# Edge tiles with a number of destination columns of their own, in a graph network's scatter by one-hot matmuls

## What was changed

Tile t of a group gets TILE_WIDTH[t] columns, from 8 for the first to 14 for the last three, 97 in all instead of 112. The one-hots, the matmuls, the keys (type or block times the width, plus the place) and the fit test go by that width. The preparation multiplies by a tensor of widths and adds in a separate pass. The last group has only four tiles and so no longer writes the columns from 20 on (LAST_COLS); a term added to the last column of targets keeps them out.

```diff
-TILE_WINDOW = 14
 TILE_START = (0, 1, 5, 8, 12, 15, 19, 23)
+TILE_WIDTH = (8, 11, 11, 12, 13, 14, 14, 14)
+LAST_COLS = TILE_START[LAST_TILES - 1] + TILE_WIDTH[LAST_TILES - 1]
+SELECT = RELS * max(TILE_WIDTH)
+KEYS = BLOCKS * max(TILE_WIDTH)
...
-                        keys = slice(c * BANK_BLOCKS * TILE_WINDOW, (c * BANK_BLOCKS + blocks) * TILE_WINDOW)
+                        width = TILE_WIDTH[t]
+                        keys = slice(c * BANK_BLOCKS * width, (c * BANK_BLOCKS + blocks) * width)
                         last = nc.tensor.matmul(
-                            to[:, 0:blocks, TILE_START[t]:TILE_START[t] + TILE_WINDOW], lo_hot[:, t, :],
+                            to[:, 0:blocks, TILE_START[t]:TILE_START[t] + width], lo_hot[:, t, :],
...
-                    nc.tensor.matmul(to[:, :, TILE_START[t]:TILE_START[t] + TILE_WINDOW], gathered[:, s, t, :],
-                                     select[:, n % SELECT_SLOTS, :].rearrange("p (r n) -> p r n", r=RELS),
+                    width = TILE_WIDTH[t]
+                    nc.tensor.matmul(to[:, :, TILE_START[t]:TILE_START[t] + width], gathered[:, s, t, :],
+                                     select[:, n % SELECT_SLOTS, 0:RELS * width].rearrange("p (r n) -> p r n", r=RELS),
...
-            step(*[v.memset(starts[:, t:t + 1], float(TILE_START[t % TILES])) for t in range(PAIR_TILES)])
+            step(*[v.memset(starts[:, t:t + 1], float(TILE_START[t % TILES])) for t in range(PAIR_TILES)],
+                 *[v.memset(widths[:, t:t + 1], float(TILE_WIDTH[t % TILES])) for t in range(PAIR_TILES)])
...
-                 v.scalar_tensor_tensor(raw_type[g, :], raw_type.bitcast(I32)[g, :], float(TILE_WINDOW),
-                                        raw_dst_big[g, :], ALU.mult, ALU.add))
-            v.scalar_tensor_tensor(raw_src[g, :], raw_src.bitcast(I32)[g, :], float(TILE_WINDOW),
-                                   raw_dst_big[g, :], ALU.mult, ALU.add).then_inc(planes_ready, 1)
+                 v.tensor_mul(tiles(raw_type), tiles(raw_type.bitcast(I32)), tile_widths))
+            step(v.tensor_mul(tiles(raw_src), tiles(raw_src.bitcast(I32)), tile_widths),
+                 v.tensor_add(raw_type[g, :], raw_type[g, :], raw_dst_big[g, :]))
+            v.tensor_add(raw_src[g, :], raw_src[g, :], raw_dst_big[g, :]).then_inc(planes_ready, 1)
...
+                 v.tensor_scalar(row_of[:, 4:5], row_of[:, 0:1], float(LAST_COLS), -16384.0, ALU.is_ge, ALU.mult),
...
+            last_target = targets[:, TRIPLES - 1:TRIPLES]
+            step(v.tensor_add(last_target, last_target, row_of[:, 4:5]))
...
-                    v.tensor_scalar(select[:, tile % SELECT_SLOTS, :], iota[:, 0:SELECT], word(n, 1, t),
+                    cols = slice(0, RELS * TILE_WIDTH[t])
+                    v.tensor_scalar(select[:, tile % SELECT_SLOTS, cols], iota[:, cols], word(n, 1, t),
                                     word(n, 0, t), ALU.is_equal, ALU.mult).then_inc(select_made, 1)
...
-                    v.tensor_scalar(key_hot[:, t, :], key_iota[:, :], word(n, 2, t), None, ALU.is_equal)
+                    cols = slice(0, BLOCKS * TILE_WIDTH[t])
+                    v.tensor_scalar(key_hot[:, t, cols], key_iota[:, cols], word(n, 2, t), None, ALU.is_equal)
```

More of the change, by code:

```diff
@@ L37 @@
 HIGH_SLACK = 64
-SELECT = RELS * TILE_WINDOW
+LAST_COLS = TILE_START[LAST_TILES - 1] + TILE_WIDTH[LAST_TILES - 1]
+SELECT = RELS * max(TILE_WIDTH)
 BLOCKS = -(-NODES // P)
@@ L42 @@
 LAST_ROWS = NODES - (BLOCKS - 1) * P
-KEYS = BLOCKS * TILE_WINDOW
+KEYS = BLOCKS * max(TILE_WIDTH)
 COUNT_COLS = BLOCKS * WINDOW
@@ L276, in build @@
         starts = sb("starts", [P, PAIR_TILES])
+        widths = sb("widths", [P, PAIR_TILES])
         base = sb("base", [P, 2])
@@ L286, in build @@
         steps_2 = sb("steps_2", [P, TRIPLES])
-        row_of = sb("row_of", [P, 4])
+        row_of = sb("row_of", [P, 5])
         case = sb("case", [P, 2])
@@ L1209, in _ @@
                  v.tensor_scalar(edge_miss[g, 2:4], edge_miss[g, 2:4], float(LOW_SLACK), None, ALU.subtract))
-            step(v.tensor_scalar(miss[g, 0:PAIR_TILES], miss[g, 0:PAIR_TILES], float(TILE_WINDOW - 1), None, ALU.subtract),
+            step(v.scalar_tensor_tensor(miss[g, 0:PAIR_TILES], miss[g, 0:PAIR_TILES], 1.0, widths[g, :], ALU.add, ALU.subtract),
                  v.tensor_reduce(worst[g, 0:1], edge_miss[g, :], AX.X, ALU.max))
@@ L1224, in _ @@
             dve.wait_ge(type_here, 3 * 16)
+            tile_widths = widths[g, :].rearrange("g (t e) -> g t e", e=1).broadcast_to((PAIRS, PAIR_TILES, P))
             step(v.tensor_scalar(raw_src.bitcast(I32)[g, :], raw_src.bitcast(I32)[g, :], 7, None,
                                  ALU.arith_shift_right),
-                 v.scalar_tensor_tensor(raw_type[g, :], raw_type.bitcast(I32)[g, :], float(TILE_WINDOW),
-                                        raw_dst_big[g, :], ALU.mult, ALU.add))
-            v.scalar_tensor_tensor(raw_src[g, :], raw_src.bitcast(I32)[g, :], float(TILE_WINDOW),
-                                   raw_dst_big[g, :], ALU.mult, ALU.add).then_inc(planes_ready, 1)
+                 v.tensor_mul(tiles(raw_type), tiles(raw_type.bitcast(I32)), tile_widths))
+            step(v.tensor_mul(tiles(raw_src), tiles(raw_src.bitcast(I32)), tile_widths),
+                 v.tensor_add(raw_type[g, :], raw_type[g, :], raw_dst_big[g, :]))
+            v.tensor_add(raw_src[g, :], raw_src[g, :], raw_dst_big[g, :]).then_inc(planes_ready, 1)
             dve.wait_ge(base_spread, 1)
```

## The program it belongs to

```python
# layer 0: 8 relations, rel_emb[r] is 128 x 128
for r in range(num_rels):
    mask = (rel_type == r)[:, None]
    msg = msg + jnp.where(mask, feat[src] @ rel_emb[r], 0)
x = layernorm(x + segment_sum(msg * edge_weight[:, None], dst))
# layer 1
att = sigmoid(x[src] @ W_att[:d] + x[dst] @ W_att[d:] + b_att)
aggregated = segment_sum((x[src] @ W_msg + b_msg) * att, dst)
# then a GRU cell on (aggregated, x), a batch norm, a residual and a layernorm
```

## Where the time went without the edit

| | before |
|---|---|
| median of 3 runs | 2470.46 us (2468.22 to 2476.78) |
| profiled execution, its own time | 2477.46 us |
| its span | 2475.7 us |
| mean granted TensorE clock | 0.931 |
| TensorE matmul busy | 2021.6 us (82%) |
| VectorE busy | 1970.5 us (80%) |
| ScalarE busy | 1187.1 us (48%) |
| GpSimd busy | 1641.6 us (66%) |

### Its profile

How to read it: one execution, slowest core, us unless ns; L and a number is a source line. 1 busy time by engine, 2 the same in 40 slices (tenths; PEclk the granted TensorE clock), 3 DMA queues, 4 the chain that set the end, 5 groups by cost and what they waited for, 6 DMA issues and landing times.

```text
span 2475.7 us, 41895 instructions
## 1 busy us (share of the span) xinstructions
PE 2021.6 (82%) x13511; PEld 1552.1 (63%) x13511; DVE 1970.5 (80%) x6582; ACT 1187.1 (48%) x2424; POOL 1641.6 (66%) x1621
## 2 busy tenths in 40 slices
PE   3766767667777778797698989899899898989996
PEld 3666666656666666666566666666666666655555
DVE  6866667667787878787698989989899898968766
ACT  2322323242434445454364655555555655668645
POOL 4777777777777777777777777777777777700000
PEclk9887888888988999899899999999999999999998
DMA  5433433434344445455355565555656556545401
GB/s 145 131 102 108 115 110 113 115 98 143 106 129 129 130 130 135 137 137 142 110 145 154 139 164 143 156 152 139 168 148 177 143 149 169 157 110 134 113 1 53
DMA packets 397222, 320.48 MB, mean 129 GB/s; under 512 B 233917, under 2 KB 344209, under 8 KB 396374
## 3 DMA queue, kind: packets, MB, share of 16 engines
q1 hardware_dynamic: 341526, 209.33, 29.8%
q0 software_dynamic: 51584, 105.75, 17.1%
q10 hardware_dynamic: 3892, 2.71, 0.5%
HBM read 214.17 MB, written 103.47 MB: 128 GB/s over the span
## 4 chain that ended last, share of the span: by engine, by line
POOL 33%; PE 27%; DVE 15%; issue 14%; ACT 7%; ACTq 3%; DMA 1%; POOLq 0%; DVEq 0%; SPq 0%
POOL space L669 33%; PE psum L1023 12%; PE psum L952 5%; DVE factors L1307 4%; DVE space L1287 4%; DVE space L1288 2%; DVE space L1281 2%; PE psum L967 2%; PE psum L981 2%; ACTq L761 2%; ACT factors L775 2%; DVE wide L1319 1%; PE psum L1127 1%; PE psum L1064 1%; ACT wide L763 1%
## 5 line engine op out<-in xcount | busy, mean ns | idle before, releaser
L669 POOL DMA_INDIRECT space<-in_x,index x1612 | 1640.1, 1017 | 520.5 <-issue 487.1
L1023 PE MATMUL psum<-factors,messages 128*128 128x481 f32 (+1 forms) x1568 | 762.4, 582 | 70.6 <-DVE factors L1307 68.7
L967 PEld LDWEIGHTS psum<-space 128*128 128x128 f32 x3224 | 492.9, 219 | 390.6 <-DMA space<-in_x,index 248.5
L952 PEld LDWEIGHTS psum<-space 128*128 128x128 f16 x6448 | 569.7, 105 | 224.5 <-issue 153.2
L967 PE MATMUL psum<-space 128*128 128x112 f32 x3224 | 519.6, 306 | 232.8 <-DMA space<-in_x,index 232.7
L952 PE MATMUL psum<-space 128*128 128x182 f16 (+1 forms) x6448 | 655.0, 255 | 38.3 <-ACT space L744 33.5
L1287 DVE TENSOR_SCALAR space<-key_iota,words 128x686 f16<-128x686 f16 x1548 | 630.7, 407 | 50.6 <-PE psum L952 50.1
L744 ACT ACTIVATE space<-psum 128x481 f16<-128x481 f32 (+1 forms) x808 | 415.3, 549 | 488.5 <-PE psum L952 488.5
L1307 DVE TENSOR_TENSOR factors<-factors,counts_in 128x481 f32<-128x481 f32 (+1 forms) x784 | 489.2, 635 | 164.5 <-ACT factors L775 163.4
L775 ACT ACTIVATE factors<-wide,messages 128x481 f32<-128x481 f32 (+1 forms) x784 | 511.9, 680 | 15.0 <-PE psum L1023 8.9
L1281 DVE TENSOR_SCALAR space<-iota,words 128x112 f32<-128x112 f32 x1548 | 477.2, 358 | 46.6 <-PE psum L967 42.7
(11 more groups left out here) (147 smaller groups left out, 923.5 us busy)
## 6 DMA issues: line engine op xcount, KB each, us to landing
count_table<-space SPq DMA_DIRECT2D x202, 453.2 KB
counts_in<-count_table SPq DMA_DIRECT2D x50, 841.8 KB
space<-in_x,index POOLq DMA_INDIRECT x1612
counts_in<-count_table SPq DMA_DIRECT2D x68, 360.8 KB
counts_in<-count_table SPq DMA_DIRECT2D x20, 481.0 KB
counts_in<-count_table SPq DMA_DIRECT2D x12, 601.2 KB
counts_in<-count_table SPq DMA_DIRECT2D x5, 721.5 KB
counts_in<-count_table SPq DMA_DIRECT2D x7, 453.2 KB
```

Of the source, the lines that this page charges most:

```text
L669: pool.indirect_dma_start(out=gathered[:, s, t, :], out_offset=None, in_=x, in_offset=bass.IndirectOffsetOnAxis(ap=index[:, tile:tile + 1] ...
L952: last = nc.tensor.matmul(to[:, 0:blocks, TILE_START[t]:TILE_START[t] + TILE_WINDOW], lo_hot[:, t, :], key_hot[:, t, keys].rearrange("p (h ...
L967: nc.tensor.matmul(to[:, :, TILE_START[t]:TILE_START[t] + TILE_WINDOW], gathered[:, s, t, :], select[:, n % SELECT_SLOTS, :].rearrange("p ...
L1023: nc.tensor.matmul(psum[:, UNIT_BANK + item.index % 2, 0:n], messages[:, b * MSG:b * MSG + FEAT], factors[:, u % FACTORS, 0:n], start=(b = ...
```

## A guess before measuring

The prediction took GpSimd's back-to-back gathers as the sweep's floor, with late gathers also waiting for TensorE. From 2470 us it took off 38, 37 from TensorE's late saving and 1 before 1250 us, giving 2432 us, range 2412 to 2460.

## On the chip

Change in run time: -0.44%.

The changed kernel takes 2465.31 us (median of seven runs, 2460.15 to 2469.05) against 2476.78 us for the kernel before in the same seven rounds: a ratio of 0.9956, 95% interval 0.9936 to 0.9976. That is 11.5 us faster, where 38 us were forecast, and above the range of 2412 to 2460 us. The forecast of 2432 us was counted from 2470.46 us, the median of the first three rounds, so 6 of the 33 us between forecast and result are the base; the saving accounts for the other 27. The profiled execution took 2460.15 us, the fastest of its seven, with a span of 2458.4 us, against 2475.7 us in the trace of before, so the two traces differ by 17.3 us, half as much again as the medians.

What follows compares the result with a forecast made beforehand.

Steps and rivals of the forecast that it cites:

- the excess: Gathers late in the sweep: 0.08 us each over the median, read as waiting for TensorE's slots, about 0.63 us per group.
- TensorE's saving: Count and sum matmuls: 0.32 + 0.23 = 0.55 us per group, 46 us over about 84 groups from 1250 to 2160 us.
- four fifths of TensorE's saving: From 1250 to 2160 us: the chain also runs over ScalarE, VectorE and issue, so 37 of 46 us count.
- The early sweep: Before 1250 us: the gathers set the pace, so only 1 us was counted as saved.
- The dense products behind the last gather: After the last gather: the dense products stay as they are, no saving.
- The longer preparation: Before the sweep: two more passes over 2048 columns, a few us, covered by four groups of gathers issued ahead.
- The way to the other side: Whole sweep: long gathers are their own slowdown, nothing before 2160 us moves, longer preparation delays the first groups: 2475 us.

## Looking back

### Why the change gave 11.5 us and not 38

**The main cause.** The sweep is paced by GpSimd, which issues 1612 gathers one after another and, from the second on, waits for nobody, so time that TensorE and VectorE save cannot show in it, except where it shortens a gather or the work left behind the last one. The gain is not absent, it is hidden: with half of the gathers left out, the kernel with 14 columns took 2233.3 us and the one with the tile's own widths 2191.6 us, so the same change was worth 41.7 us there and 11.5 us in the full kernel (2476.8 to 2465.3 us), where 38 us were forecast.

**Where it failed: a slowdown was read as a wait.** The prediction saw that a gather's mean length late in the sweep, 1043 ns, lay 80 ns above the median, and took the excess for GpSimd waiting for TensorE to give a slot back, so that faster matmuls would win it back. The trace contradicted this before the change was made. Early in the sweep, from 60 to 870 us, where TensorE waited for gathers, the mean (987 ns) already lay 40 ns above the median (947 ns). The profile has such waits as idle time ahead of the gather. After 1250 us there were 2.4 us put down to TensorE, eight times the 0.3 us that lie between any two gathers; the least slack between a slot's return and its next use was 4.5 us; and the long gathers stood at all eight places of a group, with means of 1019 to 1067 ns. With half of the gathers gone, real waits appeared, as 836 us of idle time put down to TensorE. The excess comes from VectorE, above all from its instructions that read two tensors from SBUF. With 240 two-input VectorE instructions of 0.65 us added in the first 80 groups, the mean gather there rose from 987 to 1042 ns and the kernel took 36.9 us more; with as many one-input reductions of 0.64 us, it took 987 ns and the same 2476 us. In the trace of the kernel before, the gathers that had an idle VectorE beside them 0.12 us after their start took 946 ns on average (303 gathers), those with the two-input product of the factors and counts beside them then 1287 ns (202 gathers), and those with an addition as long that reads one tensor from SBUF and one from PSUM 957 ns (57 gathers). The Trainium skill, page "SBUF — State Buffer", section "Who interferes with whom", says that VectorE and GpSimd share a pair of SBUF ports as a lock, that a VectorE instruction with two SBUF inputs contends with a GpSimd instruction that reads SBUF, and that a reduction on trn2 never contends. These two runs agree with it, 55 ns per gather against none, if the gather, whose index column lies in SBUF, counts as such a read. The same section also tells of a probe in which a two-input instruction did not stall a DMA; for these indirect gathers it did, and the measurement decides.

**A second step that was too large: TensorE's saving.** I took 0.55 us per group, 0.32 for the counts and 0.23 for the relation sums, by dividing durations by columns. The counts gave 0.24 us per group (655.0 to 606.9 us of busy time over 202 groups), the fp32 sums nothing (519.6 to 521.1 us). In the changed kernel a sum matmul of 88 columns has a mean of 308 ns and one of 112 columns 305 ns. The time of these narrow fp32 matmuls, each with fresh 128 x 128 weights, did not scale with their columns, and a price per column from one shape did not carry over. Had TensorE been the pace all the way, its saving over the 84 late groups would by this measure have been 0.24 x 84 = 20 us and not 46, an estimate from the counts' busy time.

**What the chain of waits hid.** From 1800 to 1860 us the chain of the kernel before runs over TensorE for two thirds of the time, and the prediction took four fifths of TensorE's saving as lying on the path for it. The chain only shows that TensorE was then working through a backlog of gathered rows; after the change, 44% of the same stretch's chain are gathers and their landing. The time from a group's last gather to its first sum matmul was about 2 us early in the sweep (median of groups 5 to 49) and 19 us in group 200, and 11 us there after the change. The four groups of slots absorbed this lag: no gather had to wait for it. What faster matmuls could win was that lag at the end, not the 84 groups in which it built up.

**Where the 11.5 us come from.** In the two traces the last gather starts 10.4 us earlier and the last sum matmul follows it 8.8 us sooner, 19 us in all, of which 17 are left at the end. The first part goes with the narrower one-hots on VectorE: the late gathers' mean fell from 1043 to 1023 ns. With the one-hots at full width again and only the matmuls narrow, the kernel took 2473.3 us against 2476.1 (ratio 0.9988, 0.9972 to 1.0005), the late mean was 1057 ns and the last gather came at 2174.5 us instead of 2151.6. That most of the gain is VectorE's rests on that later gather and on ratios whose intervals overlap a little. It is not mainly that the one-hots themselves hold up gathers for less time. After 1250 us, 137 gathers had the two-input product beside them 0.12 us after their start in the kernel before, 107 after the change and 144 with narrow matmuls and full-width one-hots, at 1297 to 1335 ns each, while all other gathers had means of 978, 970 and 982 ns. What these late gathers took beyond 944 ns each, the mean beside an idle VectorE after the change, adds up to 66.8 us before and 53.4 us after. Of these 13.4 us less, 10.1 are in the gathers beside the product (48.4 and 38.3 us). The product is as long and as frequent as before; with other widths its start falls differently against the gathers. Why it met fewer of them is open, and it stands on one trace of each kernel, so this part of the gain may not carry over to another schedule.

**What was right, and what was luck.** That the kernel became faster was forecast, but for a reason that did not hold: neither fewer long gathers by VectorE's timing nor a shorter lag at the end was in the sum. The early sweep gave nothing, as said: from the 33rd gather to the 641st it took 786.0 us before and 786.8 after. The dense products behind the last gather stayed as they were (286 and 288 us from the last sum matmul to the end). The longer preparation, which I held to be covered, was not wholly: the 33rd gather starts at 80.0 us where it was 77.8, although the gathers need nothing from VectorE's added passes. Two passes of 2.3 us that read two tensors from SBUF have become four, and the two gathers beside the added ones took 1.90 and 2.02 us, where the same two took 0.95 us each before, 2.0 us more in all. The way to the other side that the prediction named, that the long gathers are a slowdown of their own, had the mechanism right; but it put the end at 2475 us, as it saw neither that the one-hots' widths change that slowdown nor that the lag at the end shrinks.

### What to carry to other kernels

Look at the pace-setter's idle time before its instructions: if an engine starts each instruction with "issue" and nothing else, it is the pace, however much of the chain of waits runs over another engine. Savings elsewhere are then worth at most the lag that the other engines have at the end, unless they change how long the pace-setter's own instructions take. Where that pace-setter is GpSimd issuing indirect DMAs, count VectorE's instructions with two SBUF inputs as work on its path, even when VectorE has idle time: 240 of them cost 36.9 us here. Before a per-column price is used for a narrow fp32 matmul, look for a second shape of it in the trace.

### What the runs showed of the hardware

An indirect gather of 128 rows took 946 ns on average when VectorE was idle 0.12 us after its start. Beside a busy VectorE it took up to 1686 ns in the sweep of the full kernels, and in the kernel before up to 2.60 us beside the preparation's passes of 2.3 us. Between two of them lay 0.3 us in every case where no slot had to be waited for. One fp32 maximum of two SBUF tensors of 481 columns cost GpSimd 0.14 us on average (the 641st gather came at 897.8 us instead of 863.8, for 240 of them); a row reduction of the same length cost nothing that was measured (863.1 us). An fp32 addition of one SBUF and one PSUM tensor of 481 columns hardly lengthened the gathers beside it, 957 ns on average for 57 of them.

An fp16 one-hot of an odd number of columns was not notably slower than one of an even number. In the changed kernel 686 columns took 406 ns on average, 637 took 388, 588 took 364, 539 took 370 and 392 took 313 (from 1500 to 2130 us).
